# First two token blocks of a macaron FFN stage: order of products, buffers and loads

**Profile.** One profiled execution on the slowest core, in us unless ns is written; L12 is line 12 of the kernel. 1 busy time (PEld: TensorE's weight loads), 2 busy tenths in 40 slices (PEclk: granted clock), 3 DMA queues, 4 the chain that ended last, 5 costly groups with the idle time before them and its releaser, 6 DMA issues.

```text
span 1472.7 us, 20478 instructions; the slowest of 8 cores (1465.2 to 1472.7 us)
## 1 busy us (share of the span) xinstructions
PE 1419.1 (96%) x6656; PEld 648.9 (44%) x6656; DVE 687.3 (47%) x1287; ACT 524.1 (36%) x852; POOL 370.5 (25%) x450
## 2 busy tenths in 40 slices
PE   5898999999999999999999999999999699999998
PEld 2333444444444444444444444444444244444443
DVE  6568888872300013433524434354456365444442
ACT  2454555454222324232322233332334333333322
POOL 4055554444400000001101101012223233333331
PEclk9899999999999999999999999999999899999999
DMA  8966665636750001443444525555589553454422
GB/s 143 203 138 144 155 164 142 159 87 133 159 95 0 1 0 26 96 125 84 90 94 94 127 66 126 107 127 131 118 171 239 122 149 125 130 144 144 144 98 75
DMA packets 205512, 172.12 MB, mean 117 GB/s; under 512 B 170448, under 2 KB 170448, under 8 KB 205408
## 3 DMA queue, kind: packets, MB, share of 16 engines
q1 hardware_dynamic: 179632, 92.05, 28.1%
q0 software_dynamic: 25312, 78.66, 20.4%
q10 hardware_dynamic: 464, 0.11, 0.0%
HBM read 92.38 MB, written 58.75 MB: 103 GB/s over the span
## 4 chain that ended last, share of the span: by engine, by line
PE 89%; DMA 5%; DVE 3%; POOL 2%; issue 1%; ACT 1%; SPq 0%; DVEq 0%; POOLq 0%; ACTq 0%
PE ps L778 15%; PE ps L797 15%; PE ps L629 15%; PE ps L622 13%; PE ps L616 12%; PE ps L766 8%; PE ps L754 8%; PE ps L741 4%; DMA wr<-wr 2%; DMA S_n<-xn 2%; DMA xs<-x 1%; DVE bn L838 1%; POOL xs L508 0%; DVE xk L866 0%; ACT xn L1077 0%
## 5 line engine op out<-in xcount | busy, mean ns | idle before, releaser
L629 PE MATMUL ps<-wv,relu 128*128 128x512 bf16 x1008 | 227.5, 385 | 18.4 <-issue 13.6
L622 PE MATMUL ps<-wr,xr 128*128 128x512 bf16 x1024 | 233.1, 386 | 10.0 <-DMA wr<-wr 5.5
L778 PE MATMUL ps<-K,Q 128*128 128x512 bf16 (+3 forms) x1152 | 233.1, 361 | 0.9 <-ACT Q L1195 0.9
L797 PE MATMUL ps<-V,pT 128*128 128x512 bf16 x1056 | 233.1, 379 | 0.0
L616 PE MATMUL ps<-xk,wk 128*128 128x512 bf16 x1024 | 226.8, 382 | 4.8 <-DVE xk L866 2.8
L1170 ACT ACTIVATE pc<-ps,nmax 128x512 bf16<-128x512 f32 (+1 forms) x144 | 93.6, 651 | 273.5 <-DVE nmax L989 187.8
L778 PEld LDWEIGHTS ps<-K,Q 128*128 128x128 bf16 x1152 | 110.5, 98 | 123.3 <-issue 1.4
L629 PEld LDWEIGHTS ps<-wv,relu 128*128 128x128 bf16 x1008 | 99.7, 99 | 141.6 <-issue 26.1
L622 PEld LDWEIGHTS ps<-wr,xr 128*128 128x128 bf16 x1024 | 100.8, 99 | 136.1 <-issue 20.0
L616 PEld LDWEIGHTS ps<-xk,wk 128*128 128x128 bf16 x1024 | 100.6, 98 | 127.9 <-issue 9.2
L922 DVE SCALAR_TENSOR_TENSOR r<-ps,r 128x1024 f32<-128x1024 f32 x63 | 76.5, 1221 | 172.2 <-PE ps L629 171.9
(11 more groups left out here) (62 smaller groups left out, 1128.7 us busy)
## 6 DMA issues: line engine op xcount, KB each, us to landing
x<-S_x SPq DMA_DIRECT2D x64, 512.0 KB, 3.9
xs<-x SPq DMA_DIRECT2D x32, 512.0 KB, 5.3
S_x<-xs POOLq DMA_DIRECT2D x32, 512.0 KB, 3.6
S_x<-x POOLq DMA_DIRECT2D x32, 512.0 KB, 4.4
out<-x POOLq DMA_DIRECT2D x30, 512.0 KB, 4.0
S_n<-xn POOLq DMA_DIRECT2D x32, 256.0 KB, 5.8
wk<-wk POOLq DMA_DIRECT2D x16, 256.0 KB, 5.8
wr<-wr POOLq DMA_DIRECT2D x16, 256.0 KB, 10.1
```

The lines of the kernel that those rows point to most:

```text
L622: t = e.matmul(bank(b + h), c3(F["xr"][n % 2])[:, c, 128 * m:128 * m + 128], c3(F["wr"], 1024)[:, c, 512 * h:512 * h + 512], start=(c == 0 ...
L629: t = e.matmul(bank(b + h), c3(F["relu"])[:, c, 128 * m:128 * m + 128], c3(F["wv"], 1024)[:, c, 512 * h:512 * h + 512], start=(c == 0), st ...
L778: t = e.matmul(bank(p)[:, 0:w], q3[:, k, 128 * (i % 4):128 * (i % 4) + 128], K[:, c, k, 0:w], start=(k == 0), stop=(k == 7 and c < len(wid ...
L797: t = e.matmul(bank(p + h), c3(pT[g % RING], 128)[:, j, :], V[:, 4 * c + j, 512 * h:512 * h + 512], start=(a == 0 and j == 0), stop=(a == ...
```

**Starting point.**

| | before |
|---|---|
| time, median of 3 runs | 1475.05 us (1474.59 to 1475.51) |
| the profiled execution: its own time | 1474.22 us |
| the profiled execution: span of the slowest core | 1472.7 us (cores 1465.2 to 1472.7) |
| TensorE busy, share of the span | 1419.1 us, 96% |
| VectorE / ScalarE / GpSimd busy | 687.3 / 524.1 / 370.5 us |
| one sigmoid of r, 128x1024 (ScalarE, L1108) | 1020 ns |
| chain that ended last: TensorE / DMA / VectorE / GpSimd | 89% / 5% / 3% / 2% |

**Reference program.**

```python
x_prev = concat([zeros(B, 1, C), x[:, :-1, :]], axis=1)   # shift by one token
xr = mu_r * x + (1 - mu_r) * x_prev
xk = mu_k * x + (1 - mu_k) * x_prev
r = sigmoid(xr @ W_r.T);  k = xk @ W_k.T
ffn = r * (square(relu(k)) @ W_v.T)

x = x + 0.5 * ffn(layernorm(x))
x = x + attention(layernorm(x))
x = x + 0.5 * ffn(layernorm(x))
```

**Modification.** The x tiles 0 to 7 are all asked for at the start, where tiles 4 to 7 had waited for the eight loads of wk. Block 0's k product uses seven banks, and the turns of tiles 4 to 7 pass through the eighth and one that has been emptied, between the steps of that product. Block 1's k product follows at once, ahead of r and v of block 0; for this, block 1 gets its own normalized tile and xk, and block 0 its own relu tile. ScalarE copies turned tiles 4 to 6 out of PSUM, VectorE tile 7. Loads of wv are asked for in pairs behind the statistics of tiles 4 to 7. The lists of VectorE, ScalarE and GpSimd for blocks 0 and 1 are written out anew up to the loop that starts now at block 2. In the diff below, left-out parts are the bank order of block 0's r and v, and helpers that pick the new buffers.

```diff
-    for m in range(4):
-        put(("T", m), m)
+    for m, b in enumerate((6, 7, 2, 3)):
+        put(("T", m), b)
+    for oc, b in enumerate((0, 1, 4, 5, 6, 7, 2)):
+        put(("k", 0, oc), b)
+    for m in range(4, 7):
+        put(("T", m), 3)
+    put(("T", 7), 0)
+    put(("k", 0, 7), 3)
+    for oc, b in enumerate((4, 5, 6, 7, 2, 1, 0, 3)):
+        put(("k", 1, oc), b)
...
-    r_first = [at(f"r0_{k}", 1024, F32, aK + 32768 + 4096 * k) for k in range(2)]
+    r_first = [at(f"r0_{k}", 1024, F32, aK + 40960 + 4096 * k) for k in range(2)]
+    xk_second = at("xk1_1", 4096, BF16, aK + 8192)
+    relu_first = at("relu0", 4096, BF16, aK + 16384)
+    xnf_second = at("xnf1_1", 8 * W, BF16, aK + 24576)
...
-        if t // 4 == 4:
+        if t // 4 == 1:
+            wait_full(e, ("k", 1, 7))
+        elif t // 4 == 2:
+            wait_full(e, ("v", 0, 3))
+        elif t // 4 in (3, 4):
+            e.wait_ge(edge_done, 2)
+        elif t // 4 == 5:
...
     def sp_ffn1(e):
-        for t in range(4):
-            sp_x(e, t)
-        for k in range(8):
-            e.wait_ge(wk_ld[k], 16)
-        for t in range(4, 8):
+        for t in range(8):
             sp_x(e, t)
...
         for t in range(4):
             pool_rstd1(e, t)
-            for k in ((), (0, 1), (), (2, 3, 4, 5, 6, 7))[t]:
+            for k in ((0,), (1,), (), (2, 3, 4, 5, 6, 7))[t]:
                 pool_weights(e, "wk", F1["wk"], k, wk_ld[k])
         for k in range(8):
             pool_weights(e, "wr", F1["wr"], k, wr_ld[k])
-        for k in range(8):
-            pool_weights(e, "wv", F1["wv"], k, wv_ld[k])
         for t in range(4, 8):
             pool_rstd1(e, t)
-        pool_add(e, 0, 0)
+            for k in (2 * t - 8, 2 * t - 7):
+                pool_weights(e, "wv", F1["wv"], k, wv_ld[k])
         pool_rstd1(e, 8)
         pool_rstd1(e, 9)
+        pool_add(e, 0, 0)
+        pool_rstd1(e, 10)
         pool_add(e, 0, 1)
-        pool_rstd1(e, 10)
         pool_rstd1(e, 11)
         pool_add(e, 0, 2)
-        for n in range(1, NB):
+        pool_rstd(e, 1, 0)
+        pool_add(e, 0, 3)
+        pool_rstd(e, 1, 1)
+        pool_add(e, 1, 0)
+        pool_rstd(e, 1, 2)
+        pool_add(e, 1, 1)
+        pool_rstd(e, 1, 3)
+        pool_rstd1(e, 12)
+        pool_rstd1(e, 13)
+        pool_rstd(e, 1, 4)
+        pool_rstd1(e, 14)
+        pool_add(e, 1, 2)
+        pool_rstd(e, 1, 5)
+        pool_rstd1(e, 15)
+        for n in range(2, NB):
             pool_add(e, n - 1, 3)
-            if n == 1:
-                pool_rstd(e, 1, 0)
-                pool_rstd(e, 1, 1)
...
-    def pe_block0(e):
+    def pe_start(e):
         at_bank = {}
         for c in range(LEAD):
             e.wait_ge(wk_ld[c], 16)
             e.wait_ge(xk_done, c + 1)
+            for oc in range(7):
                 if c == 0:
                     at_bank[oc] = wait_bank(e, ("k", 0, oc))
                 mm_k(e, 0, oc, c, at_bank[oc][0])
+            if c % 2 == 1:
+                pe_turn(e, 4 + c // 2)
         for c in range(LEAD, 8):
             e.wait_ge(wk_ld[c], 16)
         e.wait_ge(xk_done, 8)
+        for oc in range(7):
             for c in range(LEAD, 8):
                 t = mm_k(e, 0, oc, c, at_bank[oc][0])
             t.then_inc(at_bank[oc][1], 1)
+        pe_turn(e, 7)
+        b, f = wait_bank(e, ("k", 0, 7))
+        for c in range(8):
+            t = mm_k(e, 0, 7, c, b)
+        t.then_inc(f, 1)
+        for c in range(LEAD):
+            e.wait_ge(xk_done, 8 + c + 1)
+            for oc in range(8):
+                if c == 0:
+                    at_bank[oc] = wait_bank(e, ("k", 1, oc))
+                mm_k(e, 1, oc, c, at_bank[oc][0])
+        e.wait_ge(xk_done, 16)
+        for oc in range(8):
+            for c in range(LEAD, 8):
+                t = mm_k(e, 1, oc, c, at_bank[oc][0])
+            t.then_inc(at_bank[oc][1], 1)
         for c in range(8):
             e.wait_ge(wr_ld[c], 16)
+        for m in range(4):
+            pe_r(e, 0, m)
+        e.wait_ge(sq_done, 8)
+        for c in range(8):
+            e.wait_ge(wv_ld[c], 16)
             for m in range(2):
                 if c == 0:
+                    at_bank[m] = wait_bank(e, ("v", 0, m))
+                t = mm_v(e, 0, m, c, at_bank[m][0])
                 if c == 7:
                     t.then_inc(at_bank[m][1], 1)
         for m in range(2, 4):
+            pe_v(e, 0, m)
 
...
+    def dve_pairs(e, n, j):
+
+        dve_diff(e, n, 2 * j, 2 * j + 2)
+        e.wait_ge(d_done, 4 * n + j + 1)
+        dve_mix(e, n, "xk", 2 * j, 2 * j + 2)
+
+    def turned(e, t):
+
+        m = t % 4
+        p, h = wait_filled(e, ("T", t))
+        return (c3(xnf_buf(t // 4), W)[:, :, PAD + 128 * m:PAD + 128 * m + 128],
+                p.bitcast(BF16).rearrange("p (c q) -> p c q", q=128), h)
+
+    def dve_turn(e, t):
+        dst, src, h = turned(e, t)
+        e.tensor_copy(dst, src).then_inc(h, 1)
+
+    def dve_edge(e, n):
+
+        if n > 0:
+            e.wait_ge(xr_done, 8 * n + 8)
+        dst = xnf_second if n == 0 else F1["xnf"]
+        e.tensor_copy(c3(dst, W)[:, :, PAD - 1:PAD], c3(xnf_buf(n), W)[:, :, W - 1:W]).then_inc(edge_done, 1)
+
+    def dve_start(e):
+        for t in range(4):
+            dve_stats1(e, t)
         for m in range(4):
             dve_turn(e, m)
         for m in range(4):
         e.wait_ge(edge_set, 1)
         e.wait_ge(mu_ld, 16)
         for j in range(4):
-            dve_diff(e, 0, 2 * j, 2 * j + 2)
-            e.wait_ge(d_done, j + 1)
-            dve_mix(e, 0, "xk", 2 * j, 2 * j + 2)
+            dve_pairs(e, 0, j)
+            if j == 0:
+                dve_edge(e, 0)
+            dve_stats1(e, 4 + j)
+        dve_turn(e, 7)
+        for t in range(4, 8):
+            wait_emptied(e, ("T", t))
+        e.wait_ge(edge_done, 1)
+        for j in range(4):
+            dve_pairs(e, 1, j)
         dve_mix(e, 0, "xr", 0, 8)
+        e.wait_ge(xk_done, 16)
+        dve_mix(e, 1, "xr", 0, 8)
+        dve_edge(e, 1)
 
...
-        for t in range(4):
-            dve_stats1(e, t)
-        dve_mix0(e)
-        for t in range(4, 8):
-            dve_stats1(e, t)
-        e.wait_ge(edge_done, 1)
-        for t in range(4, 8):
-            dve_turn(e, t)
-        dve_diff_all(e, 1)
-        dve_xk(e, 1, 0, 8)
-        dve_xr(e, 1, 0, 8)
-        dve_edge(e, 1)
+        dve_start(e)
+        dve_stats1(e, 8)
+        dve_stats1(e, 9)
         dve_gate(e, 0, 0)
+        dve_stats1(e, 10)
         dve_gate(e, 0, 1)
-        dve_stats1(e, 8)
+        dve_stats1(e, 11)
         dve_gate(e, 0, 2)
+        dve_stats2(e, 0)
         dve_gate(e, 0, 3)
-        for t in range(9, 12):
-            dve_stats1(e, t)
-        dve_stats2(e, 0)
         dve_stats2(e, 1)
-        for n in range(1, NB):
-            if n > 1:
-                dve_gate(e, n - 1, 3)
+        dve_diff_all(e, 2)
+        dve_xk(e, 2, 0, 8)
+        dve_gate(e, 1, 0)
+        dve_stats2(e, 2)
+        dve_gate(e, 1, 1)
+        dve_stats2(e, 3)
+        dve_stats1(e, 12)
+        dve_stats1(e, 13)
+        dve_xr(e, 2, 0, 8)
+        dve_edge(e, 2)
+        dve_stats2(e, 4)
+        dve_stats1(e, 14)
+        dve_gate(e, 1, 2)
+        dve_stats2(e, 5)
+        dve_stats1(e, 15)
+        for n in range(2, NB):
+            dve_gate(e, n - 1, 3)
             dve_stats2(e, 4 * n - 2)
             dve_stats2(e, 4 * n - 1)
...
+    def act_relu_first(e, lo, hi):
+        for oc in range(lo, hi):
+            p, h = wait_filled(e, ("k", 0, oc))
+            e.activation(relu_first[:, S * oc:S * oc + S], p, AF.Relu).then_inc(h, 1)
+
+    def act_turn(e, t):
+        dst, src, h = turned(e, t)
+        e.copy(dst, src).then_inc(h, 1)
 
         for t in range(4):
             act_norm1(e, t)
+        for t in range(4, 7):
+            act_norm1(e, t)
+            act_turn(e, t)
+        act_relu_first(e, 0, 2)
+        act_norm1(e, 7)
+        act_relu_first(e, 2, 8)
         for oc in range(8):
-            act_relu(e, 0, oc)
-            if oc in (3, 5, 7):
-                act_norm1(e, 4 + oc // 2 - 1)
-        act_gate(e, 0, 0)
-        act_gate(e, 0, 1)
-        act_norm1(e, 7)
-        act_gate(e, 0, 2)
-        act_gate(e, 0, 3)
-        for n in range(1, NB):
+            wait_emptied(e, ("k", 0, oc))
+            z = relu_first[:, S * oc:S * oc + S]
+            e.activation(z, z, AF.Square).then_inc(sq_done, 1)
+        for oc in range(8):
+            act_relu(e, 1, oc)
+        for m in range(4):
+            act_gate(e, 0, m)
+        for t in range(8, 12):
+            act_norm1(e, t)
+        act_norm2(e, 0)
+        act_norm2(e, 1)
+        act_gate(e, 1, 0)
+        act_norm2(e, 2)
+        act_gate(e, 1, 1)
+        act_norm2(e, 3)
+        act_norm1(e, 12)
+        act_norm1(e, 13)
+        act_gate(e, 1, 2)
+        act_norm2(e, 4)
+        act_gate(e, 1, 3)
+        act_norm1(e, 14)
+        act_norm2(e, 5)
+        act_norm1(e, 15)
+        for n in range(2, NB):
```

(71 more changed lines are left out.)

**Effect.** Change in run time: -0.62%.

The changed kernel takes 1466.07 us (median) against 1475.28 us for the kernel before on the same chip: a ratio of 0.9938, 95% interval 0.9918 to 0.9957, or 9.2 us less. The span of the profiled execution's slowest core fell from 1472.7 to 1464.4 us.

The account below looks back on a forecast made before the run. TensorE was taken to bound the whole program. The third block's k was to end near 140 us, 7.5 us sooner than before, with TensorE unchanged behind it: 1467 us, range 1460 to 1473.

Parts of the forecast that it names:

- The cause: In block 0, the second k product fills the time in which wr and wv arrive, so those waits should go.
- The early tiles as a cost: Asking for x tiles 4 to 7 ahead of wk holds the first k back perhaps 3 us, ending near 43.
- way to a slower end: Eight x tiles at once starve wk: first k ends 12 us later, time near 1479 us; chance of slower 0.06.
- The sum of the start: After the first k near 43 us, the second k ends at 58, r at 72, v at 86.
- The loss behind it: In blocks 1 and 2, the other engines' order holds r's last tile back about 9 us; third k ends near 140.

**Why the prediction hit the time and missed the cause.**

The time was forecast as 1467 us, the third k's end as 140 us; measured were 1466.07 and 138.88. The main cause of the gain, though, is not the one that was named: asking for four x tiles at the start, by itself, brings 6.6 of the 7.5 us that the whole change brings on the same chip, and the new order of the products nothing that the runs can tell from none.

**The cause: missed.** The forecast said that the second k product, put into the time in which wr and wv arrive, takes away the waits of block 0's r for its weights wr. What brings the gain is that x tiles 4 to 7 are asked for at the start. The kernel before with nothing but that took 1468.4 us against 1475.0, where the whole change took 1467.6 on the same chip. With block 0's r put back ahead of the second k and all else kept, the 256 products of block 0's k, r, v and block 1's k were done at 84.87 us, where the whole change had 84.53 and the kernel before 92.73. Before, the DMA engines were 56% busy from 10 to 20 us, and the four tiles then ran beside wr, whose last loads needed up to 29.8 us to land. Asked for early, with nothing else changed, they fill that hole, wr lands within 22.7 us, and r waits for it 0.5 us instead of 5.5. About 4 us more came from products and turns that had run at half the granted clock behind those waits: four products of r took 1.86 us there, where four take 1.02 at full clock. The loads of wv do not explain it: with the whole change but the four tiles late, wr took up to 28.8 us although wv was asked for 18 us later than in the changed kernel, where wr took up to 22.9. By the Trainium skill's "DMA: Bandwidth & Descriptors" (Queues, rings and completion order) each DMA engine goes round between the queues that have work for it, so what one queue asks for during another's load slows that load; the landing times of wr agree, 29.8 us with the tiles beside it and 22.7 without. The step that failed was reading the waits for wr as fixed, so that only other work put in their place could hide them, when most of their length came from what ran beside the loads.

One thing stays open. In the whole change r begins at 56.7 us, after the 53 us or so at which wr had landed before, so the new order might have hidden the waits without faster loads. It cannot be had without the early tiles, though, as block 1's k needs them: with the whole change but tiles 4 to 7 asked for after wk the kernel took 1484.8 us, where the kernel before took 1472.85 on that chip, as the turns inside the first k waited 18.9 us.

**The early tiles as a cost: missed.** The forecast charged them 3 us of the first k, and its way to a slower end was that they starve wk. With the early tiles alone the first k took 16.45 us, as before (16.53), and ended about 0.7 us later by the medians of the eight cores. In the whole change it took 19.9 us, ending at 41.88 (43 forecast), for another reason, so that the 3 us came out by luck. Four turns of 0.61 us now stand between its products, and three of them wait 0.27 us each, some 3 us in sum. These turns wait for statistics that VectorE works in between xk's pairs, and the steps keep VectorE's beat of 3.9 us, as the rows of the changed kernel show:

```profile
24.63 0.69 DVE L892 TENSOR_TENSOR xr<-xnf 128x1024 bf16<-128x1024 bf16 x1
...
28.53 0.68 DVE L892 TENSOR_TENSOR xr<-xnf 128x1024 bf16<-128x1024 bf16 x1
...
32.43 0.69 DVE L892 TENSOR_TENSOR xr<-xnf 128x1024 bf16<-128x1024 bf16 x1
```

**The sum of the start: right.** Second k, r and v were counted to 58, 72 and 86 us, and ended at 56.9, 70.7 and 84.5. The sum could come out because it counts durations from the first k's end on, whichever part lets them follow without a wait.

**The loss behind it: right in its places.** The forecast had the turned tiles of block 2 at 96 us, its xk at 104, the second sigmoid of block 1 at 112 and the fourth near 130; the trace has 92.5, 102.4, 110.4 and 128.2. Within that, VectorE's difference ahead of xk was counted at 2.3 us and took 4.3. Block 1's last r tile was to be held back 9 us: it was by 8.6, of which 1.9 fell on the tile ahead of it, and its 16 products then took 6.3 us instead of 3.6, at a granted clock of 0.57 from 110.5 to 117 us. With the first two sigmoids put ahead of the normalizations the waits inside r vanished and the third k waited 7.7 us instead; it ended 2.8 us sooner, and the kernel took 1462.5 us, where the kernel before took 1472.85 on that chip. So the order of these steps does hold time back, but what empties the banks behind them is close on its heels: about 13 us of idle or slow TensorE remain in that stretch in the changed kernel, as before the change.

**Why the number held.** The start was counted at 86 us and came at 84.5, and a loss behind it was counted that the trace has. A right sum is no proof of its cause: the forecast bundled early loads and new order into one sum, and only running each alone told them apart.

**What to carry to other kernels.**

When an engine waits for a load, look at what else the DMA engines move during it and whether they stood idle earlier; moving the competing load into that hole may do what a rebuilt order does. When a change has several parts that could all explain a gain, price each part by itself against the trace before, for one line may hold most of it. And look behind a wait before it is taken away: here a wait that came from a fixed list of small steps moved in large part to the next step of that list.

**What the runs showed of the hardware.**

- TensorE's granted clock fell in and behind waits. With tiles 4 to 7 asked for late it was 0.50 (1.2 GHz) in a stretch of 10 us in which TensorE stood idle. In the kernel before it was 0.50 from 48.4 to 56.8 us, behind waits of 2.4 and 2.1 us for wr: 4 products took 1.86 us there, as against 1.02 ahead of that in the same product. Means of 0.74 to 0.89 in longer stretches with waits are a mix of this level and full clock. The Trainium skill's "TensorE: Matmul & The Clock Gate" (Part 1: The HAM clock gate) has 1.2 GHz as the idle state and 2.4 GHz as the busy one; the rows agree, with 0.50 in the idle stretch and 1.00 from 57 to 95 us of the changed kernel, where TensorE is busy throughout.
- VectorE's difference of 4096 elements took 4.31 us in the changed kernel against 2.30 before. GpSimd's addition ran from 92.27 to 94.62 us; the difference began 0.2 us behind it, at 92.47, and ended 2.16 us after it. All eight cores show this (4.27 to 4.31 us). GpSimd's next small step then took 1.39 us instead of 0.57. In the kernel before the difference began first and kept its 2.30 us, and the small step of GpSimd that began 0.06 us behind it took 2.65. By these rows the one that begins second waits for the other; no run isolates it.
